# The last layer's feed-forward stage takes over the row norms of the attention and routes by blocks of four sequences

### What does this kernel compute?

```python
def _L3_xattn_ref(q, k, v, mask, gamma, beta):
    ...
    x = jnp.einsum('bst,btd->bsd', attn, v)
    mu = jnp.mean(x, axis=-1, keepdims=True)
    var = jnp.mean(jnp.square(x - mu), axis=-1, keepdims=True)
    xhat = (x - mu) * jax.lax.rsqrt(var + EPS)
    return xhat * gamma + beta

def _L3_ffn_ref(x, Wg, bg, Wi, Wo, A, B):
    logits = jnp.einsum('bsd,ed->bse', x, Wg) + bg
    scores = jax.nn.softmax(logits, axis=-1)
    topv, topi = jax.lax.top_k(scores, TOP_K)
    w = jnp.sum(jax.nn.one_hot(topi, E, dtype=x.dtype) * topv[..., None], axis=-2)
    base = jnp.einsum('bsd,fd->bsf', x, Wi)
    lora_low = jnp.einsum('bsd,erd->bser', x, A)
    lora = jnp.einsum('bser,efr->bsef', lora_low, B)
    h = jax.nn.relu(base[:, :, None, :] + lora)
    expert_out = jnp.einsum('bsef,df->bsed', h, Wo)
    return jnp.einsum('bse,bsed->bsd', w, expert_out)

x = x + jnp.tanh(g_xattn[3]) * _L3_xattn_ref(_layernorm(x, axis=-1), ctx_1024, ctx_1024, mask, gamma, beta)
x = x + jnp.tanh(g_ffn[3]) * _L3_ffn_ref(_layernorm(x, axis=-1), Wg, bg, Wi, Wo, A, B)
```

### Which lines change?

The attention's result is written to Z, and the attention ends with the factors of its row norm. The feed-forward stage finishes the rows: subtract the mean, multiply by gamma (times the gate), scale, add to X, take statistics, all on VectorE. It does so for eight sequences before the units and for the other eight at the units named in ROW. Routing goes by four groups of four sequences; groups 1 to 3 are done at the units that the tables name. For these groups the inverse root is computed on VectorE from an integer start and three steps, in two halves; for group 0 ScalarE's square root stays. The normalisation and turning of groups 1 to 3 move from before the units to within them, on ScalarE and TensorE. The hidden buffers no longer lie in Z.

```diff
+        NEWTON_STEPS = 12
+
+        def inverse_root(c, k, lo, hi, W, WI):
+
+            v, y = SMALL[:, 0, lo:hi], RSTD[:, lo:hi]
+            c.wait()
+            if k == 0:
+                c.step(nc.vector.tensor_scalar(WI, v.bitcast(I32), 1, None, ALU.logical_shift_right))
+            elif k == 1:
+                c.step(nc.vector.tensor_scalar(y.bitcast(I32), WI, -1.0, float(0x5f3759df), ALU.mult, ALU.add))
+            elif k == 2:
+                c.step(nc.vector.tensor_scalar(v, v, -0.5, None, ALU.mult))
+            elif k % 3 == 0:
+                c.step(nc.vector.tensor_tensor(W, y, y, ALU.mult))
+            elif k % 3 == 1:
+                c.step(nc.vector.tensor_tensor(W, W, v, ALU.mult))
+            else:
+                c.step(nc.vector.scalar_tensor_tensor(out=y, in0=W, scalar=1.5, in1=y, op0=ALU.add, op1=ALU.mult))
...
                         def copy_rows(b):
                             act.wait_ge(s_f, b + 1)
                             act.wait_ge(s_rec, b + 1)
-                            nc.scalar.mul(Y[:, b, :], fbank(b), RS[:, 1, b:b + 1]).then_inc(s_y, 1)
+                            nc.scalar.mul(Z[:, b, :], fbank(b), RS[:, 1, b:b + 1]).then_inc(s_y, 1)
...
                         deviation(3, 0, B)
-                        act.wait_ge(s_ok, 3)
-                        for b in range(B):
-                            nc.scalar.activation(Z[:, b, :], Y[:, b, :], ACT.Identity, bias=SMALL[:, 2, b:b + 1],
-                                                 scale=RSTD[:, b:b + 1]).then_inc(s_hat, 1)
...
                             nc.gpsimd.tensor_tensor(X[:, b, :], X[:, b, :], GB[:, 1, :], ALU.add).then_inc(s_xb, 1)
-                        for b in range(B):
-                            pool.wait_ge(s_xb, b + 1)
-                            pool.wait_ge(s_gm, b + 1)
-                            nc.gpsimd.tensor_tensor(X[:, b, :], X[:, b, :], Z[:, b, :], ALU.add).then_inc(s_x, 1)
+                        pool.wait_ge(s_xb, B)
...
                         row_factors(dve, ch, s_sd, 3, s_ok, 0, B)
-                        for b in range(B + 3):
-                            if b < B:
-                                dve.wait_ge(s_hat, b + 1)
-                                nc.vector.tensor_tensor(Z[:, b, :], Z[:, b, :], GB[:, 0, :], ALU.mult).then_inc(s_gm, 1)
-                            if b >= 3:
-                                x_stats(b - 3)
+                        dve.wait_ge(s_ok, 3)
...
-                WB = sb_in(c, "l3f_WB", [P, T])
-                zrow = Z.rearrange("p b d -> p (b d)")
-                HB = lambda u: zrow[:, (u % HELD) * BANK:(u % HELD + 1) * BANK]
-                HR = lambda u: zrow[:, (HELD + u % HELD) * BANK:(HELD + u % HELD + 1) * BANK]
+                WB = sb_in(c, "l3f_WB", [P, 2, BANK])
+                HRB = sb_in(c, "l3f_HR", [P, 2, HELD, BANK])
+                GM = sb_in(c, "l3f_GM", [P, D])
+                NW = sb_in(c, "l3f_NW", [P, R])
+                NI = sb_in(c, "l3f_NI", [P, R], I32)
...
+                banks = ((4, 5), (6, 7), (6, 7), (4, 5))
...
+                ROW = {2: 8, 3: 9, 4: 10, 5: 11, 9: 12, 10: 13, 13: 14, 15: 15}
+                ROOT = {0: (1, 0), 1: (1, 1), 6: (2, 0), 7: (2, 1), 15: (3, 0), 16: (3, 1)}
+                NORMS = {1: 1, 7: 2, 16: 3}
+                TURN = {2: 1, 8: 2, 17: 3}
+                LOGITS = {3: 1, 9: 2, 18: 3}
+                SHIFT = {4: 1, 10: 2, 19: 3}
+                ORDER = {5: 1, 11: 2, 20: 3}
+                PARTS = {6: 1, 12: 2, 20: 3}
+                PIECES = {7: 1, 13: 2, 21: 3}
+                DIAGONAL = {4: 1, 10: 2, 18: 3}
...
+                        sp.dma_start(GM[:, :], I["l3_gb_rows"][:, 0, :]).then_inc(s_gl, 16)
...
-                            pe.wait_ge(s_zd, i + 1)
-                            pe.wait_ge(s_za, i + 1)
-                            if i >= 2:
-                                pe.wait_ge(s_zta if i % 2 else s_ztd, i // 2)
+                            if i < 2:
+                                pe.wait_ge(s_zd, i + 1)
+                                pe.wait_ge(s_za, i + 1)
+                            else:
+                                pe.wait_ge(s_za, 2 * i)
+                            if i // 2 == 2:
+                                pe.wait_ge(s_cp, 6)
+                            if i // 2 == 3:
+                                pe.wait_ge(s_x, R)
...
+                            pe.wait_ge(s_lo, n + 1)
+                            if what == 2:
+                                pe.wait_ge(s_cp, 3 * n + 1)
...
-                        logits(0, 0, FIRST)
-                        for i in range(2, pairs):
-                            turn(i)
-                        logits(1, FIRST, SPLIT)
-                        pe.wait_ge(s_one, 3)
+                        logits(0)
+                        pe.wait_ge(s_one, 4)
...
-                            if u < 2:
-                                logits(1, SPLIT + u * 4, SPLIT + u * 4 + 4)
+                            if u in TURN:
+                                turn(2 * TURN[u])
+                                turn(2 * TURN[u] + 1)
+                            if u in LOGITS:
+                                logits(LOGITS[u])
                             if 2 <= u < N + 2:
                                 second(u - 2)
-                            if u in first_piece:
-                                for q in range(*first_piece[u]):
+                            if u in PIECES:
+                                for q in range(3 * PIECES[u], 3 * PIECES[u] + 3):
...
                             if u < N:
                                 read(u)
-                            if u == 2:
-                                exponential(1)
+                            if u in NORMS:
+                                for b in range(group[NORMS[u]].start, group[NORMS[u]].stop):
+                                    normalise(b)
+                            if u in TURN:
+                                columns(2 * TURN[u])
+                                columns(2 * TURN[u] + 1)
+                            if u in SHIFT:
+                                exponential(SHIFT[u])
                             if u == 3:
                                 cols_high(1)
-                            if u in first_piece:
-                                for q in range(*first_piece[u]):
+                            if u in PIECES:
+                                for q in range(3 * PIECES[u], 3 * PIECES[u] + 3):
...
-                        nc.gpsimd.memset(LO[:, :, :, :], 0.0).then_inc(s_one, 1)
                         nc.gpsimd.memset(ONES[:, :], 1.0).then_inc(s_one, 1)
+                        pool.wait_ge(s_gl, 16)
+                        nc.gpsimd.tensor_scalar(GM[:, :], GM[:, :], GATES[:, 3:4], None, ALU.mult).then_inc(s_gm, 1)
+                        pool.wait_ge(s_ok, 1)
+                        for at in (E4 * RK, 32 + E4 * RK):
+                            nc.gpsimd.memset(LO[:, :, :, at:at + E4 * RK], 0.0).then_inc(s_one, 1)
...
-                            if u in (3, 6, 8):
-                                diagonal({3: 1, 6: 2, 8: 3}[u])
+                            if u in DIAGONAL:
+                                diagonal(DIAGONAL[u])
...
+                        def scaled(b):
+
+                            dve.wait_ge(s_gm, 1)
+                            ch.step(nc.vector.scalar_tensor_tensor(out=Z[:, b, :], in0=Z[:, b, :], scalar=MV[:, b, 0:1],
+                                                                   in1=GM[:, :], op0=ALU.subtract, op1=ALU.mult))
+
+                        def add_rows(b):
+                            nc.vector.scalar_tensor_tensor(out=X[:, b, :], in0=Z[:, b, :], scalar=RSTD[:, b:b + 1],
+                                                           in1=X[:, b, :], op0=ALU.mult, op1=ALU.add).then_inc(s_row, 1)
+
+                        def x_stats(b):
+                            dve.wait_ge(s_row, b + 1)
+                            ch.step(stats(b, X))
+
+                        def finish(bs):
+                            for step in (scaled, add_rows, x_stats):
+                                for b in bs:
+                                    step(b)
+                                ch.wait()
+
+                        def variance(g):
+                            for b in range(group[g].start, group[g].stop):
+                                ch.step(nc.vector.bn_aggr(MV[:, b, :], STATS[:, b, :]))
+                            ch.wait()
+                            ch.step(nc.vector.tensor_scalar(SMALL[:, 0, group[g]], MV[:, group[g], 1], LN_EPS, None, ALU.add))
+
+                        def factors(g):
+                            ch.wait()
+                            nc.vector.scalar_tensor_tensor(out=SMALL[:, 2, group[g]], in0=MV[:, group[g], 0], scalar=-1.0,
+                                                           in1=RSTD[:, group[g]], op0=ALU.mult, op1=ALU.mult).then_inc(s_ok, 1)
+
```

(96 more changed lines are left out.)

16 lines of the change are left out of this document (removed).

### What did one profiled run look like?

How to read it: one execution, slowest core, us unless ns; L and a number is a source line. 1 busy time by engine, 2 the same in 40 slices (tenths; PEclk the granted TensorE clock), 3 DMA queues, 4 the chain that set the end, 5 groups by cost and what they waited for, 6 DMA issues and landing times. The chain is left out here.

```text
span 1593.7 us, 28302 instructions
## 1 busy us (share of the span) xinstructions
PE 1323.9 (83%) x9642; PEld 1110.3 (70%) x9642; DVE 1131.5 (71%) x2469; ACT 909.3 (57%) x1952; POOL 719.7 (45%) x753
## 2 busy tenths in 40 slices
PE   2699977899999999879984679999778965656898
PEld 0445565799999999735564579999776841345687
DVE  6447756688888988559965647898565658785654
ACT  3236652677777877557732348778426357464432
POOL 2223201467766776513320128888402940453444
PEclk8699997999999999899995789999899988676999
DMA  5000003556657666220012216777511000101000
GB/s 187 1 1 1 1 11 118 193 206 262 253 220 267 243 238 256 93 96 1 1 54 93 80 52 247 253 251 251 186 35 54 1 0 1 34 1 62 1 27 27
DMA packets 60780, 173.69 MB, mean 109 GB/s; under 512 B 10256, under 2 KB 42000, under 8 KB 51040
## 3 DMA queue, kind: packets, MB, share of 16 engines
q1 hardware_dynamic: 53152, 151.42, 26.6%
q0 software_dynamic: 7488, 20.46, 3.7%
HBM read 155.34 MB, written 16.52 MB: 108 GB/s over the span
## 5 line engine op out<-in xcount | busy, mean ns | idle before, releaser
L1812 POOL TENSOR_TENSOR l0m_e_DL<-l0m_e_DN,l0m_e_DH 128x256 fp32r<-128x256 f32 x192 | 175.2, 922 | 96.6 <-ACT l0m_e_DH L1655 95.2
L1720 DVE TENSOR_TENSOR l0m_e_UL<-l0m_e_U,l0m_e_UH 128x512 fp32r<-128x512 f32 x192 | 168.7, 884 | 10.9 <-ACT l0m_e_UH L1645 10.4
L1581 PE MATMUL PS<-l0m_e_CH,l0m_e_UH 128*128 128x256 f32 x480 | 138.4, 288 | 2.0 <-DVE l0m_e_CL L1755 2.0
L1581 PE MATMUL PS<-l0m_e_CL,l0m_e_UH 128*128 128x256 f32 x480 | 136.5, 284 | 0.0
L1581 PE MATMUL PS<-l0m_e_CH,l0m_e_UL 128*128 128x256 f32 x480 | 136.5, 284 | 0.0
L1645 ACT CAST l0m_e_UH<-l0m_e_U 128x512 fp32r<-128x512 f32 x192 | 117.9, 615 | 0.0
L1812 POOL TENSOR_TENSOR l1m_e_DL<-l1m_e_DN,l1m_e_DH 128x256 fp32r<-128x256 f32 x96 | 86.9, 921 | 16.6 <-ACT l1m_e_DH L1655 15.5
L1581 PEld LDWEIGHTS PS<-l0m_e_CH,l0m_e_UH 128*128 128x128 f32 x480 | 92.7, 193 | 2.2 <-ACT l0m_e_UH L1645 2.2
L1581 PEld LDWEIGHTS PS<-l0m_e_CH,l0m_e_UL 128*128 128x128 f32 x480 | 92.8, 193 | 0.0
L1581 PEld LDWEIGHTS PS<-l0m_e_CL,l0m_e_UH 128*128 128x128 f32 x480 | 92.8, 193 | 0.0
L1614 PE MATMUL PS<-l0m_e_DH,l0m_e_HH 128*128 128x256 f32 x312 | 89.0, 285 | 4.5 <-issue 2.6
(11 more groups left out here) (610 smaller groups left out, 4753.5 us busy)
## 6 DMA issues: line engine op xcount, KB each, us to landing
l0m_e_U<-in_l_up SPq DMA_DIRECT2D x24, 2048.0 KB
l0m_e_DN<-in_l_down SPq DMA_DIRECT2D x24, 1024.0 KB
l1m_e_U<-in_l_up SPq DMA_DIRECT2D x24, 1024.0 KB, 6.3
l1m_e_DN<-in_l_down SPq DMA_DIRECT2D x24, 512.0 KB, 3.9
CTX<-in_ctx SPq DMA_DIRECT2D x2, 2048.0 KB, 10.3
l1a_GA<-results_by_choice SPq DMA_DIRECT2D x16, 256.0 KB, 6.0
l1m_c_GA<-results_by_choice SPq DMA_DIRECT2D x16, 256.0 KB, 4.3
Z<-in_l_b_rows SPq DMA_DIRECT2D x24, 128.0 KB, 3.0
```

Of the source, the lines that this page charges most:

```text
L1581: ins = nc.tensor.matmul(hb(u)[:, a * SLOTS:(a + 1) * SLOTS], w[:, f % RING, k, a, :], x[:, t % 2, k, :], start=(p == 0), stop=(p == len(p ...
L1720: nc.vector.tensor_tensor(UL[:, f % RING, :, :, :], U[:, t % 2, :, :, f * P:(f + 1) * P], UH[:, f % RING, :, :, :].bitcast(F32), ALU.subtr ...
L1812: nc.gpsimd.tensor_tensor(DL[:, f % RING, :], DN[:, t % 2, f, :], DH[:, f % RING, :].bitcast(F32), ALU.subtract).then_inc(s_dl, 1)
```

### How long did it take before?

| what | value |
|---|---|
| time, median of 3 runs | 1597.98 us (1592.46 to 1606.96) |
| profiled execution, its own time | 1595.48 us |
| span of the profiled execution | 1593.7 us |
| TensorE busy | 1323.9 us, 83% |
| VectorE busy | 1131.5 us, 71% |
| ScalarE busy | 909.3 us, 57% |
| GpSimd busy | 719.7 us, 45% |
| mean granted TensorE clock, share of full | 0.912 |
| first transfer of the feed-forward stage issued at | 1436.74 us |
| first unit's first matmul at | 1463.42 us |

### What happened to the run time?

Run time went up by 1.3%.

The changed kernel takes 1619.49 us (median of four runs, 1612.24 to 1623.18) where the kernel before takes 1597.32 us beside it: a ratio of the means of 1.0126 with a 95% interval of 1.0067 to 1.0185, about 20 us slower. The profiled execution of the changed kernel took 1619.45 us, with a span of 1617.7 us.

What follows compares the result with a forecast made beforehand. The prediction took the end to be set by a serial attention tail, then by TensorE. Its terms, -14.4 + 5.8 + 1.9 + 6, gave about -1 us, taken as -3 us for overlap: 1595 us, between 1584 and 1606.

Steps and rivals of the forecast that it cites:

- The attention's tail of 15.4 us: After the last attention rows, three engines scale, add and measure sixteen sequences while TensorE idles; the change removes this, 15.4 us.
- 1 us of it comes back ahead of the first unit: Before the first unit: VectorE finishes four sequences first, other work leaves; first unit 1 us later from the stage's start.
- the VectorE work of 4.91 us beside GpSimd's split of the weights: Before the first unit: two normalisations that took 4.91 us beside GpSimd's split were to leave this path.
- 5.8 us of turns: Inside the units: six turns enter TensorE's stream, about half of 1.97 us each at the high clock, 5.8 us together.
- 1.9 us of logits: Inside the units: one more group of logits adds 1.86 us.
- The row of 1.97 us: Profile time taken for one turn at the low clock, and halved for the high clock.
- 12 us in place of 6.25: Inside the units: routings, roots and eight finished rows in VectorE's order leave TensorE idle 12 us, 6 us more.
- -3 us instead of -1 us: Whole kernel: the terms sum to about -1 us; some stalls overlap the moved work, so -3 us was taken.
- the case against: Strongest way to the other side: 18 us of TensorE idle time, then the lower clock, about 1606 us.
- The strongest way to the other side: In the units: three groups each stall TensorE 6 us, at turn and pieces; 18 us idle, lower clock, about 1606 us.
- 8 in 100 to a loss of over 1%: Whole kernel: chance 0.08 of slower by over 1%, beside 0.80 within 1% and 0.12 faster by over 1%.

Runs made afterwards that it cites:

- the three edits: Changed kernel with the eight later rows not finished, later roots' correction steps left out and unit 7's routing pieces copied before the normalisation: 0.9990 of before.
- The takeover of the norms: Against the kernel before: VectorE finishes all sixteen sequences ahead of the units, routing by four and twelve, nothing added to the units: ratio 1.0012.

### Why was the prediction wrong?

I predicted 1595 us, no change, with a range from 1584 to 1606; the kernel takes 1619.49 us, a ratio of 1.0126 to before. The main cause: the change puts row finishing, inverse roots and three routings in place of one into VectorE's order inside the units (the 32 steps of the feed-forward stage's main loop), and there TensorE waits for that chain of work. It is idle for 26.4 us there in place of 6.4, and the clock granted to it over the units falls from 0.97 to 0.90 of full. With the finishing of eight rows and the correction steps of the roots taken from VectorE's order in the units, and ScalarE's copies of the routing pieces put ahead of a normalisation that waits for a root, the time from the last layer's first transfer (the mask's) to the end fell from 230.9 us to 210.7, where the kernel before has 211.4; the time was then equal to that of before (a ratio of 0.9971 to 1.0009).

Point by point:

- *The attention's tail of 15.4 us goes, and 1 us of it comes back ahead of the first unit: 14.4 us earlier.* Right, to within 1.3 us. The first unit's matmul moved from 81.1 to 68.0 us after the mask transfer, 13.1 us: the feed-forward stage begins 15.1 us earlier, and 2.0 us come back where I had 1. One part of that small sum was wrong. I let the VectorE work of 4.91 us beside GpSimd's split of the weights leave the path, but three additions of 5.52 us beside the same split (4.70 us) took its place.
- *Moved work adds 5.8 us of turns (the TensorE transposes of a pair of sequences) and 1.9 us of logits to TensorE.* The sum of 7.7 us was near, partly by luck. The row of 1.97 us that I took for one turn holds eight transposes, and a turn has four, so the turns were priced at twice their length. Those moved into the units took 2.10, 1.04 and 1.78 us for two each, 4.9 us; all at the pace of the middle one they would have taken 3.1. With the rows and the root's correction steps left out and the copies put first, TensorE was busy 7.0 us longer than before (125.15 against 118.19 us): that is what the moved work costs together with what is left of the low clock.
- *VectorE's rows, roots and routings in the units make TensorE idle for 12 us in place of 6.25, 6 us more.* This is the step that failed. The mechanism was right and the size was not: idle time is 26.4 us, 20 us more. The 12 us had no working behind them: I took about twice the idle time of before, without adding up what enters VectorE's order, and the only length that I gave for such an operation, 0.4 us, was one from ahead of the units. Three parts were missing from it. With the eight rows left out alone, 10.8 us of the last layer went (6.2 us of idle time and, at a higher clock, 4.8 us of TensorE's busy time): a row takes about 2.4 us in the units, and in each its addition to X waits for GpSimd's addition (1.41 us in place of 0.48). With the correction steps of the roots left out alone, 7.6 us went: nine dependent operations for each group, most of 0.16 us and 0.20 us from start to start, but 1.19 and 1.11 us for two that met GpSimd's additions. With the copies alone put first, 3.9 us went: ScalarE held the copies that TensorE needed behind a normalisation that needed VectorE's root.
- *Some of the stalls overlap with the moved work, so -3 us instead of -1 us.* Wrong, and in the wrong direction. Stalls cost more than their own length: with the same matmuls, TensorE was busy for 130.8 us in the changed kernel and for 125.2 us with the three edits, at a mean granted clock of 0.90 and 0.96, so 5.7 us at least are the price of the low clock. The granted clock was 0.58 of full from 1480 to 1500 us, between the levels of 1.2 and 2.4 GHz and nearer the lower one, and 0.99 in the 20 us after. My sum had no term for it; the lower clock stood only in the case against. The matmul that spreads the routing weights (two records) took 2.05 us after the stall of 5.8 us, at a granted clock of 0.50, and 1.02 us in the kernel before, at 1.00. The Trainium skill, "TensorE: Matmul & The Clock Gate", Part 1, describes a gate that halves the clock after idleness and gives it back after sustained work; by these two durations the trace agrees.
- *The strongest way to the other side: 18 us of idle time and the lower clock, 1606 us.* This is the case that came, stalls at the turns (5.4 us) and around the pieces (13.2 and 5.8 us), but it was 8 us short in idle time. Giving 8 in 100 to a loss of over 1% was too little, with VectorE's order already known to leave TensorE idle for 6.25 us around one routing.

The sum as measured: the first unit 13.1 us earlier, idle time 20.0 us more, moved work about 7 us, low clock about 5.7 us, which is +19.6 us, and from the mask transfer to the end the kernel grew by 19.5 us (211.4 to 230.9). The means of the timed runs differ by 20.1 us and the medians by 22.2 us; what goes beyond 19.5 us I put down to scatter in the untouched layers, since the mask transfer was issued anywhere between 1380.9 and 1389.0 us in the seven executions profiled.

The takeover of the norms was not the loss: with it alone, and the routing of before, the kernel took 1.0012 of the time before (0.9996 to 1.0029), with the units unchanged at 124.7 us and the first unit 2.8 us later than before. So the takeover alone brings no earlier start. The 13 us come only when half of the rows and three quarters of the normalisation and turning wait until the units, and what stands in the units then takes them back and 20 us more. What remains open is how much of the eight rows' 10.8 us is GpSimd's doing: a kernel in which the additions do not meet it, at the same place in the order, was not run. From the lengths it is at most 8 us of VectorE's time (8 times 1.41 less 0.42), and less in the end, for with the rows gone four other operations met GpSimd's additions and took 1.14 to 1.17 us each.

### What carries over to other kernels?

When work is moved from ahead of a pipelined loop into it, take its durations from the loop, beside what the other engines do there, and add them up along the one engine whose order they enter. Here 34.5 us of added VectorE work, in an engine that was busy half of the time, made 20 us of idle TensorE. An engine with spare time on average is not spare in the units where a group has to be ready. Where an engine's order holds both a copy that the bottleneck needs now and work that itself waits, put the copy first: the order alone was worth 3.9 us in the one trace taken. And see what stands right behind an operation that sets GpSimd going: here it waited for the end of GpSimd's addition, whether it was a row's addition or a small step of the routing.

### What did the hardware show that I had not expected?

In these traces a VectorE operation with two inputs in on-chip memory (SBUF) that started in the midst of a GpSimd operation reading there ended only behind it. The addition to X took 0.48 us with GpSimd idle, 1.41 us when it started in GpSimd's addition of 1.41 us, and among the three of 5.52 us one took 4.73 us beside GpSimd's split of 4.70 us. The one that had started first was not held: the subtraction in the units kept 0.48 us in seven of eight rows, though GpSimd's addition began in its midst. One product with two such inputs (L3613, 1.22 us) was not held although it started 0.57 us into GpSimd's diagonal product; that one lasted 2.69 us where its shortest took 1.55, so GpSimd may have been the one that waited there, which is not shown. Size did not matter: a product of two 128 by 4 tiles took 1.19 us in place of 0.16. The same befell two operations with one input: a shift of a 128 by 4 tile (L2232) took 4.45 us in place of 0.17 beside GpSimd's second split, and the addition of a constant to one (L3666) 1.10 us in place of 0.17 beside GpSimd's addition. The read of a unit, with one of its inputs in PSUM, the memory that TensorE writes (L3623), kept 0.69 us in the five units where it started in the midst of a GpSimd operation. The statistics, with one input, kept 0.41 us in the midst of GpSimd's additions in the attention of the kernel before; in the units of the changed kernel they met none. The Trainium skill, "SBUF — State Buffer", section "Who interferes with whom", calls the pair of ports that VectorE and GpSimd share "an exclusive lock", which a VectorE instruction with two SBUF inputs needs against GpSimd's reads; the trace agrees in all eight additions in the units.
